# Two normalisations of a routed audio layer: square root on ScalarE and reciprocal on VectorE instead of GpSimd's power

## The chip, the cores and the metric

The kernel runs on one core of a Trainium2 chip. A core has five engines with a list of instructions each: TensorE (PE, with its weight loads shown apart as PEld), VectorE (DVE), ScalarE (ACT), GpSimd (POOL) and SyncE (SP, which here only issues transfers). They wait for each other by semaphores. The metric is the time of one execution on the device in microseconds (us), taken as the median of several runs. All data are 32-bit floats unless a line says otherwise.

## The reference: what is computed

32 sequences of 125 positions with 64 channels go through three parts. The first is a convolution of 9 taps to 128 channels (117 positions remain), scaled by the norm of its window, then tanh, a bias and relu; call the result h. The second is a linear attention with decay over the positions, added to h. The third is a mixture of experts: each token goes to the 2 best of 8 experts, each of which is a network of spline layers. The attention and the experts each start with a normalisation without weights:

```
def _layernorm(x, axis=-1, eps=1e-05):
    m = jnp.mean(x, axis=axis, keepdims=True)
    v = jnp.var(x, axis=axis, keepdims=True)
    return (x - m) / jnp.sqrt(v + eps)
...
h = _L0_tok_ref(x, L0_tok_kernel, L0_tok_bias)
h = h + _L0_attn_ref(_layernorm(h, axis=-1), ...)
h = h + _L0_ffn_ref(_layernorm(h, axis=-1), ...)
```

The change concerns these two normalisations, called the first and the second below.

## The kernel before, in words

The kernel has two parts. In the **group part** the 32 sequences go in 8 groups of 4 (`NG`, `GB`), with the 117 positions on the partitions and four sequences side by side. In the **tile part** the 7488 routed token rows (3744 tokens, two experts each) go in 66 tiles of 128 through the experts; it starts when the last row lies in the DRAM buffer `routed`.

The group part is a pipeline written out by hand: a loop over `it` from 0 to 9 on every engine, in which each engine does its share of group `it` (conv, tanh, first normalisation), of group `it - 1` (attention, second statistics) and of group `it - 2` (second normalisation, gate, choice of experts); GpSimd sends the rows of group `it - 3`. Each engine takes its list in the order in which it is written, so an instruction that waits holds up all that stands behind it.

A group's first normalisation goes like this. VectorE makes statistics of `h` (L722), gathers mean and variance (`dve_moments1`, L733) and adds the epsilon (`ve1`, L738). GpSimd raises that to the power -1/2 (`pool_rstd1`, L624), VectorE makes `shift1` = -mean x rstd (`dve_shift1`, L748), and ScalarE writes `xn` = h x rstd + shift (`act_xn`, L532, one instruction for each of the four sequences). TensorE transposes xn (L395), ScalarE copies the result out of PSUM (`act_xnT`, L544), and TensorE makes k and q from it (L406, L411). Between the transposes and L406 stand ten matmuls of the next group's conv (L381), as long as there is a next group. Then come x2T (L461), v (L424), the logits of the group before (L476), the scores (L435) and o (L447); VectorE takes these up as `v` (L772), `lg` (L844), `am` (L783) and `h2` (L796). The second normalisation is the same from `h2` on: L805, L816, the add at L821, the power at L635, `shift2` at L759; ScalarE writes the first half of `rows` with it (L575).

VectorE also scales the experts' 48 weight blocks in this part, five in each pass (`dve_weight`, L347, 128x1024). SyncE loads them ten ahead and stores the scaled ones to DRAM. GpSimd's list of a pass is the power of group `it - 2`, eight indirect DMAs that send the rows of group `it - 3` to `routed` (`pool_rows`, L652; they need the row numbers `pos` of L916), and the power of group `it`:

```
for it in range(NSTEP):
    pool_rstd2(pool, it - 2)
    pool_rows(pool, it - 3, 0, GB * TOPK)
    pool_rstd1(pool, it)
```

The first matmul of tile 0 needs `xr`, which is loaded from `routed` once the rows of the last three groups have landed. ScalarE uses the functions Square, Tanh, Identity, Copy, Exp, Abs and Relu, and its list holds one table load, at the start.

Of the kernel before, what the change touches and what calls it, by code (L numbers as in the profile page):

```python
# [14 lines left out]
B, L, C = 32, 125, 64  # L15
# [35 lines left out]
for _name, _n in (("ident", D), ("decay", S), ("before", S), ("ones", D), ("expert", NE),  # L51
                  ("dump", 1), ("token", B), ("tile", NT + 1), ("half", B), ("minushalf", GB),
                  ("band", S), ("b_tok", D), ("b_v", S), ("b_o", D), ("region", NE)):
    _cols[_name] = (_at, _at + _n)
    _at += _n
# [3 lines left out]
def constants():  # L59

    c = np.zeros((D, NCONST), np.float32)

    def put(name, a):
        c[:a.shape[0], _cols[name][0]:_cols[name][1]] = a

    put("ident", np.eye(D))
    s, t = np.arange(S)[:, None], np.arange(S)[None, :]
    put("decay", np.where(t > s, 0.1 * 0.9 ** np.maximum(t - 1 - s, 0), 0.0))
    put("before", (s < t).astype(np.float32))
    put("ones", np.ones((D, D)))  # L70
    put("expert", np.tile(np.arange(NE), (D, 1)))
    put("dump", TOK + np.arange(D)[:, None])
    put("token", np.arange(B)[None, :] * S + np.arange(D)[:, None])
    put("tile", np.tile(np.arange(NT + 1), (D, 1)))
    l, w = np.arange(L)[:, None], np.arange(S)[None, :]
    put("band", ((l >= w) & (l < w + K)).astype(np.float32))
    put("half", np.full((D, B), 0.5))
    put("minushalf", np.full((D, GB), -0.5))
    put("region", np.tile(np.arange(NE) * REG, (D, 1)))
    return c  # L80


def audio_tower(nc, xtok, x2, wconv, wattn, battn, wgate, wraw, wbase, consts, out):
    with ExitStack() as ctx:
# [56 lines left out]
        wsq = sb("wsq", [S, B])  # L141
        wnorm = sb("wnorm", [S, B])
# [10 lines left out]
        ve1 = [sb(f"ve1{p}", [S, GB]) for p in range(2)]  # L153
# [11 lines left out]
        ve2 = [sb(f"ve2{p}", [S, GB]) for p in range(2)]  # L165
# [44 lines left out]
        def tokens(b, n):  # L210
# [26 lines left out]
            "hb_ready", "stats1", "aggr1", "var1", "rstd1_ready", "shift1_ready", "xn_ready", "xnT_done", "xnT_ready",  # L237
            "q_done", "k_done", "v_done", "qT_ready", "kT_ready", "v_ready", "scores_done", "am_ready", "o_done", "h2_ready", "stats2", "aggr2", "var2", "rstd2_ready", "shift2_ready",
# [283 lines left out]

        def act_xn(act, g):

            if not 0 <= g < NG:
                return
            p = g % 2
            act.wait_ge(s["shift1_ready"], g + 1)
            if due(g - 1):
                act.wait_ge(s["xnT_done"], g - 1)  # L530
            for b in range(GB):
                a = nc.scalar.activation(xn[p][:, b, :], h[p][:, b, :], ACT.Identity,  # L532
                                         bias=shift1[p][:, b:b + 1], scale=rstd1[p][:, b:b + 1])
            a.then_inc(s["xn_ready"], 1)
# [80 lines left out]

        def pool_rstd1(pool, g):

            if not 0 <= g < NG:
                return
            p = g % 2  # L620
            pool.wait_ge(s["var1"], g + 1)
            if due(g - 1):
                pool.wait_ge(s["xn_ready"], g - 1)
            pool.tensor_tensor(rstd1[p][:], ve1[p][:], const("minushalf", S), ALU.pow  # L624
                               ).then_inc(s["rstd1_ready"], 1)

        def pool_rstd2(pool, g):

            if not 0 <= g < NG:
                return  # L630
            p = g % 2
            pool.wait_ge(s["var2"], g + 1)
            if due(g - 1):
                pool.wait_ge(s["x2_ready"], g - 1)
            pool.tensor_tensor(rstd2[p][:], ve2[p][:], const("minushalf", S), ALU.pow  # L635
                               ).then_inc(s["rstd2_ready"], 1)
# [88 lines left out]
        def dve_moments1(dve, g):  # L725
# [9 lines left out]
            dve.wait_ge(s["aggr1"], g + 1)  # L735
            if due(g - 1):
                dve.wait_ge(s["rstd1_ready"], g - 1)
            nc.vector.tensor_scalar(ve1[p][:], mv1[p][:, :, 1], EPS_LN, None, ALU.add).then_inc(s["var1"], 1)  # L738

        def dve_shift1(dve, g):  # L740
# [4 lines left out]
            dve.wait_ge(s["rstd1_ready"], g + 1)  # L745
            if due(g - 1):
                dve.wait_ge(s["xn_ready"], g - 1)
            nc.vector.scalar_tensor_tensor(shift1[p][:], mv1[p][:, :, 0], -1.0, rstd1[p][:], ALU.mult, ALU.mult  # L748
                                           ).then_inc(s["shift1_ready"], 1)

        def dve_shift2(dve, g):
# [56 lines left out]
        def dve_moments2(dve, g):  # L808
# [9 lines left out]
            dve.wait_ge(s["aggr2"], g + 1)  # L818
            if due(g - 1):
                dve.wait_ge(s["rstd2_ready"], g - 1)  # L820
            nc.vector.tensor_scalar(ve2[p][:], mv2[p][:, :, 1], EPS_LN, None, ALU.add).then_inc(s["var2"], 1)  # L821
# [263 lines left out]
        def _(act):  # L1085
# [3 lines left out]
            for it in range(NSTEP):  # L1089
# [8 lines left out]
                act_xn(act, it)  # L1098
# [111 lines left out]
        def _(pool):  # L1210
# [323 lines left out]
```

## Time and profile before

| | us |
|---|---|
| median of 3 runs | 1021.89 |
| lowest, highest | 1018.93, 1023.76 |
| profiled execution, its own time | 1024.15 |
| its span, first to last instruction | 1022.5 |
| busy in the span: TensorE | 941.8 (92%) |
| VectorE | 856.2 (84%) |
| ScalarE | 628.7 (61%) |
| GpSimd | 265.8 (26%) |
| TensorE's mean granted clock | 0.955 of full |

The span is that of the profiled execution; the 1.65 us that its own time has beyond it lie around the first and the last instruction. The busy shares are means over two parts with different limits: in the tile part TensorE is full, in the group part no engine is. Idle time of an engine costs nothing unless another waits for what that engine does next.

### The profile page before, as it was taken

What the parts mean: (1) busy time and instruction counts of PE and PEld (TensorE: products, weight loads), DVE (VectorE), ACT (ScalarE), POOL (GpSimd) and SP (SyncE); (2) the same over time, 40 slices, a digit from 0 to 9 for tenths busy, and PEclk for the clock granted to TensorE, in tenths of its full rate; (3) what the DMA queues carried; (4) which work ended last, traced back from release to release, by engine and by line L of the source; (5) the groups of instructions that cost most, each with busy time, mean ns of one, the idle gap of its engine ahead of it and who ended that gap; (6) DMA issues with size and microseconds to landing.
All of it is one profiled execution on the core that took longest, in us unless ns stands there. A gap on an engine that the chain in (4) does not pass through costs nothing.

```text
span 1022.5 us, 26670 instructions
## 1 busy us (share of the span) xinstructions
PE 941.8 (92%) x7970; PEld 914.7 (89%) x7970; DVE 856.2 (84%) x1813; ACT 628.7 (61%) x1467; POOL 265.8 (26%) x221
## 2 busy tenths in 40 slices
PE   6888863499999999999999999999999999999985
PEld 5676743499999999999999999999999999999974
DVE  3888887389888888888888888888888888888954
ACT  1334341486766677777776667777777666777731
POOL 2157777101112212121112212111111121212113
PEclk9797966599999999999999999999999999999999
DMA  8999995221000100000015685200000001000001
GB/s 330 368 369 374 374 377 203 71 85 32 11 11 10 12 12 10 13 10 10 10 23 182 212 254 167 57 13 10 10 10 10 10 10 12 11 11 12 6 3 11
DMA packets 57223, 95.36 MB, mean 93 GB/s; under 512 B 9256, under 2 KB 38920, under 8 KB 57064
## 3 DMA queue, kind: packets, MB, share of 16 engines
q1 hardware_dynamic: 42440, 86.56, 24.1%
q0 software_dynamic: 14752, 8.44, 6.1%
q8 instruction: 13, 0.21, 0.1%
q14 instruction: 18, 0.15, 0.0%
HBM read 267.40 MB, written 32.82 MB: 294 GB/s over the span
## 4 chain that ended last, share of the span: by engine, by line
PE 84%; DVE 5%; POOL 4%; issue 3%; DMA 2%; ACT 1%; SPq 0%; DVEq 0%; POOLq 0%
PE bank L1048 51%; PE bank L1060 26%; POOL routed L652 4%; PE bank L381 2%; PE bank L406 1%; DMA xs<-x 1%; PE bank L1037 1%; PE bank L411 1%; DMA wg<-wgate 1%; ACT xn L532 1%; PE bank L476 1%; PE bank L424 0%; DVE feat_mid L1432 0%; PE bank L435 0%; DVE feat_mid L1426 0%
## 5 line engine op out<-in xcount | busy, mean ns | idle before, releaser
L1048 PE MATMUL bank<-feat_in,wb 128*128 128x128 f32 x4752 | 544.0, 276 | 4.2 <-DVE feat_in L1386 4.2
L1048 PEld LDWEIGHTS bank<-feat_in,wb 128*128 128x128 f32 x4752 | 538.6, 193 | 4.4 <-DVE feat_in L1386 4.4
L1060 PE MATMUL bank<-wb,feat_mid 128*128 128x128 f32 x2376 | 278.4, 276 | 11.0 <-DVE feat_mid L1432 11.0
L1060 PEld LDWEIGHTS bank<-wb,feat_mid 128*128 128x128 f32 x2376 | 272.4, 193 | 11.8 <-DVE feat_mid L1432 11.8
L1233 POOL DMA_INDIRECT out<-ye,tag x66 | 124.4, 1885 | 485.6 <-ACT ye L1169 451.8
L1142 ACT ACTIVATE g<-bank 128x256 f32<-128x256 f32 x66 | 25.3, 384 | 229.8 <-PE bank L1048 229.8
L1426 DVE SCALAR_TENSOR_TENSOR feat_mid<-u_mid,p_mid 128x256 f32<-128x256 f32 x264 | 94.6, 421 | 2.3
L1110 ACT ACTIVATE dist_mid<-u_mid 128x256 f32<-128x256 f32 x264 | 87.5, 405 | 1.4 <-DVE u_mid L1394 1.4
L1241 POOL DMA_DIRECT2D tag<-routed x66 | 37.3, 566 | 187.1 <-DMA out<-ye,tag 176.0
L652 POOL DMA_INDIRECT routed<-rows,pos x64 | 79.9, 1248 | 22.8 <-issue 22.8
L1353 DVE SCALAR_TENSOR_TENSOR feat_in<-th_in,u_in 128x128 f32<-128x128 f32 x66 | 19.3, 292 | 74.1 <-PE bank L1048 74.1
L1412 DVE TENSOR_TENSOR a_mid<-a_mid,m_mid 128x1024 f32<-128x1024 f32 x66 | 80.7, 1223 | 0.5 <-ACT a_mid L1160 0.5
L1420 DVE SCALAR_TENSOR_TENSOR p_mid<-a_mid,z_mid 128x1024 f32<-128x1024 f32 x66 | 80.7, 1222 | 0.2
L1432 DVE TENSOR_TENSOR feat_mid<-p_mid,feat_mid 128x1024 f32<-128x1024 f32 x66 | 80.6, 1221 | 0.0
L1414 DVE SCALAR_TENSOR_TENSOR z_mid<-z_mid,m_mid 128x1024 f32<-128x1024 f32 x66 | 80.5, 1219 | 0.0
L1160 ACT ACTIVATE a_mid<-m_mid 128x1024 f32<-128x1024 f32 x66 | 69.2, 1049 | 8.2 <-DVE m_mid L1406 8.1
L1162 ACT ACTIVATE z_mid<-m_mid 128x1024 f32<-128x1024 f32 x66 | 69.1, 1047 | 0.0
L1153 ACT ACTIVATE dist_mid<-dist_mid 128x1024 f32<-128x1024 f32 x66 | 68.9, 1044 | 0.0
L381 PE MATMUL bank<-wc,xs 128*117 128x128 f32 (+1 forms) x320 | 53.9, 313 | 11.1 <-DMA wg<-wgate 10.1
L1110 ACT ACTIVATE dist_in<-u_in 128x128 f32<-128x128 f32 x264 | 60.0, 297 | 4.4
L381 PEld LDWEIGHTS bank<-wc,xs 128*117 128x117 f32 (+1 forms) x320 | 45.3, 205 | 16.8 <-DMA wg<-wgate 10.1
L1380 DVE SCALAR_TENSOR_TENSOR feat_in<-u_in,p_in 128x128 f32<-128x128 f32 x264 | 58.9, 287 | 0.1
(134 smaller groups left out, 958.7 us busy)
## 6 DMA issues: line engine op xcount, KB each, us to landing
wb<-w_scaled SPq DMA_DIRECT2D x390, 512.0 KB
wst<-wraw SPq DMA_DIRECT2D x48, 576.0 KB, 7.9
wb<-wbase SPq DMA_DIRECT2D x396, 64.0 KB
w_scaled<-wst SPq DMA_DIRECT2D x42, 512.0 KB, 8.1
xr<-routed SPq DMA_DIRECT2D x66, 64.0 KB, 1.8
xs<-x SPq DMA_DIRECT2D x8, 250.0 KB, 6.3
out<-h SPq DMA_DIRECT2D x8, 234.0 KB
tag<-routed POOLq DMA_DIRECT2D x66, 1.0 KB, 2.0
```

What stands on the lines that cost most here:

```text
L381: mm = pe.matmul(conv_ps[p][:, b, :], xs[p][0:n, b * L + 2 * j:b * L + 2 * j + S], wc[0:n, j * D:(j + 1) * D], start=(j == 0), stop=(j == ...
L652: pool.indirect_dma_start(routed, bass.IndirectOffsetOnAxis(pos[g % 3][:, i:i + 1], 0), rows[g % 3][:, i // TOPK, i % TOPK, :], None).then ...
L1048: mm = pe.matmul(hid_ps[p][k // 2][:, k % 2, :], wb[k][:, c, :], feat_in[p][:, c, :], start=(c == 0), stop=(c == KC - 1))
L1060: mm = pe.matmul(y_ps[p], feat_mid[p][:, c, f, :], wb[4 + f][:, c, :], start=(f == 0 and c == 0), stop=(f == 1 and c == KC - 1))
L1110: a = nc.scalar.activation(dist[:, i], u[:], ACT.Abs, scale=2.0 / H_GRID, bias=1.0 / H_GRID - (i + 1))
L1160: nc.scalar.activation(a2_mid[:], m_mid[:], ACT.Square, scale=ROOT_HALF, bias=2 * ROOT_HALF).then_inc(s["a2_mid_ready"], 1)
L1233: pool.indirect_dma_start(out, bass.IndirectOffsetOnAxis(tag[p][:, 1:2].bitcast(I32), 0), ye[p][:], None, compute_op=ALU.add).then_inc(s[" ...
L1412: nc.vector.tensor_tensor(a2_mid[:], a2_mid[:], m_mid[:], ALU.mult).then_inc(s["x_mid_ready"], 1)
L1414: nc.vector.scalar_tensor_tensor(z2_mid[:], z2_mid[:], -1.0, m_mid[:], ALU.mult, ALU.mult).then_inc(s["y_mid_ready"], 1)
L1420: nc.vector.scalar_tensor_tensor(p_mid[:], a2_mid[:], 2.0 / 3.0, z2_mid[:], ALU.add, ALU.min).then_inc(s["p_mid_ready"], 1)
L1426: a = nc.vector.scalar_tensor_tensor(feat_mid[p][:, i], u_mid[p][:], left_of(i), p_mid[:, i], ALU.is_lt, ALU.mult)
L1432: nc.vector.tensor_tensor(feat_mid[p][:, NP:NB], p_mid[:], feat_mid[p][:, 0:NP], ALU.subtract).then_inc(s["feat_mid_ready"], 1)
```

## The change

Both powers leave GpSimd, and with them the adds of the epsilon on VectorE (`ve1`, `ve2`). In their place ScalarE takes the square root of variance plus epsilon in one instruction (the epsilon is its bias), and VectorE makes the reciprocal directly ahead of `shift1` and `shift2`. Sqrt needs another table than the other functions in ScalarE's list, so the change places the loads by hand: one ahead of the roots of a pass and one behind them, each forced by an activation on one column whose result (`unread`) nobody reads. GpSimd's list of a pass keeps the row DMAs alone.

```diff
+        def act_sd1(act, g):
...
+            p = g % 2
+            act.wait_ge(s["aggr1"], g + 1)
+            if due(g - 1):
+                act.wait_ge(s["rstd1_ready"], g - 1)
+            nc.scalar.activation(sd1[p][:], mv1[p][:, :, 1], ACT.Sqrt, bias=EPS_LN).then_inc(s["sd1_ready"], 1)
...
+        def act_table(act, at, f):
+
+
+            nc.scalar.activation(unread[:, at:at + 1], const("ones", S)[:, 0:1], f)
...
-            pool.tensor_tensor(rstd1[p][:], ve1[p][:], const("minushalf", S), ALU.pow
-                               ).then_inc(s["rstd1_ready"], 1)
...
             i.then_inc(s["aggr1"], 1)
-            dve.wait_ge(s["aggr1"], g + 1)
-            if due(g - 1):
-                dve.wait_ge(s["rstd1_ready"], g - 1)
-            nc.vector.tensor_scalar(ve1[p][:], mv1[p][:, :, 1], EPS_LN, None, ALU.add).then_inc(s["var1"], 1)
 
         def dve_shift1(dve, g):
...
+            dve.wait_ge(s["sd1_ready"], g + 1)
+            if due(g - 1):
+                dve.wait_ge(s["xn_ready"], g - 1)
+            nc.vector.reciprocal(rstd1[p][:], sd1[p][:]).then_inc(s["rstd1_ready"], 1)
             dve.wait_ge(s["rstd1_ready"], g + 1)
-            if due(g - 1):
-                dve.wait_ge(s["xn_ready"], g - 1)
             nc.vector.scalar_tensor_tensor(shift1[p][:], mv1[p][:, :, 0], -1.0, rstd1[p][:], ALU.mult, ALU.mult
                                            ).then_inc(s["shift1_ready"], 1)
...
                 act_x2_again(act, it - 2)
-                act_xn(act, it)
+                if it <= NG:
+                    act_table(act, 2 * it, ACT.Sqrt)
+                    act_sd1(act, it)
+                    act_xn(act, it)
+                    act_sd2(act, it - 1)
+                    act_table(act, 2 * it + 1, ACT.Tanh)
...
             for it in range(NSTEP):
-                pool_rstd2(pool, it - 2)
                 pool_rows(pool, it - 3, 0, GB * TOPK)
-                pool_rstd1(pool, it)
```

`act_sd2`, `dve_shift2` and `dve_moments2` are written or changed in the same way for the second normalisation. The line numbers of the changed kernel differ a little from those of the kernel before.

ScalarE's list in the middle of the group part, from the gate's exponential (`e`) to the first half of `rows`, before; `rows<-rows` is the copy `act_x2_again`:

```order
L606 ACTIVATE e<-dlg 117x4
L585 ACTIVATE rows<-rows 117x4x128
L532 ACTIVATE xn<-h,shift,rstd 117x128 x4
L544 ACTIVATE xnT<-bank 128x468
L575 ACTIVATE rows<-h,shift,rstd 117x128 x4
```

The same place now; `sd` is a root, the first of the first normalisation and the second of the second:

```order
L633 ACTIVATE e<-dlg 117x4
L612 ACTIVATE rows<-rows 117x4x128
L548 ACT_TABLE_LOAD
L548 ACTIVATE unread<-cst 117x1
L532 ACTIVATE sd<-mv 117x4
L559 ACTIVATE xn<-h,shift,rstd 117x128 x4
L543 ACTIVATE sd<-mv 117x4
L548 ACT_TABLE_LOAD
L548 ACTIVATE unread<-cst 117x1
L571 ACTIVATE xnT<-bank 128x468
L602 ACTIVATE rows<-h,shift,rstd 117x128 x4
```

Six instructions have come in: load, forcing activation and root ahead of `xn`; root, load and forcing activation between `xn` and `xnT`.

VectorE's list at the same place, from the first variance to the second, before (`h<-bank` is h2, `e<-e` the first step of the gate):

```order
L733 BN_AGGR mv<-st 117x2 x4
L738 TENSOR_SCALAR ve<-mv 117x4
L796 TENSOR_TENSOR h<-bank,hb 117x512
L805 BN_STATS st<-h 117x6 x4
L748 SCALAR_TENSOR_TENSOR shift<-mv,rstd 117x4
L816 BN_AGGR mv<-st 117x2 x4
L821 TENSOR_SCALAR ve<-mv 117x4
L896 TENSOR_SCALAR e<-e 117x4
```

The same place now:

```order
L738 BN_AGGR mv<-st 117x2 x4
L801 TENSOR_TENSOR h<-bank,hb 117x512
L810 BN_STATS st<-h 117x6 x4
L749 RECIPROCAL rstd<-sd 117x4
L751 SCALAR_TENSOR_TENSOR shift<-mv,rstd 117x4
L821 BN_AGGR mv<-st 117x2 x4
L897 TENSOR_SCALAR e<-e 117x4
```

The two adds are gone, and a reciprocal stands directly ahead of `shift`, which so depends on the instruction before it. The second reciprocal stands likewise directly ahead of `shift2`, between the first and the other four weight blocks of the pass.

## Rows read from the trace of the kernel before

**Rows 1.** The page, part 4: the chain that ended last, by line.

```profile
PE bank L1048 51%; PE bank L1060 26%; POOL routed L652 4%; PE bank L381 2%; PE bank L406 1%; DMA xs<-x 1%; PE bank L1037 1%; PE bank L411 1%; DMA wg<-wgate 1%; ACT xn L532 1%; PE bank L476 1%; PE bank L424 0%; DVE feat_mid L1432 0%; PE bank L435 0%; DVE feat_mid L1426 0%
```

**Rows 2.** Windows of the group part: busy time of PE, its clock, DMA share, GB/s.

```profile
78.00:80.00 2.00, 2.00 (x10) 0.50 1.02 405
114.00:116.00 2.00, 2.00 (x12) 1.00 1.01 391
```

**Rows 3.** Waits of VectorE in the group part: us in total, times, longest.

```profile
DVE lg L844 <- PE bank L476: 6.2, 4, 1.6
DVE shift L748 <- POOL rstd L624: 4.8, 4, 1.3
```

**Rows 4.** Timeline of VectorE, shift1: start, us, line, out<-in, idle before.

```profile
59.72 0.15 DVE L748 SCALAR_TENSOR_TENSOR shift<-mv,rstd 117x4 f32<-117x4 f32 x1
...
76.05 0.16 DVE L748 SCALAR_TENSOR_TENSOR shift<-mv,rstd 117x4 f32<-117x4 f32 x1 [1.34 <-POOL rstd L624]
...
127.84 0.16 DVE L748 SCALAR_TENSOR_TENSOR shift<-mv,rstd 117x4 f32<-117x4 f32 x1 [1.34 <-POOL rstd L624]
...
144.08 0.16 DVE L748 SCALAR_TENSOR_TENSOR shift<-mv,rstd 117x4 f32<-117x4 f32 x1 [0.97 <-POOL rstd L624]
```

**Rows 5.** Timeline of VectorE and GpSimd in step 3, ahead of shift1 at 76.05.

```profile
72.94 0.17 DVE L738 TENSOR_SCALAR ve<-mv 117x4 f32<-117x4 f32 x1
...
73.11 0.69 DVE L796 TENSOR_TENSOR h<-bank,hb 117x512 f32<-117x512 f32 x1
...
73.97 0.97 POOL L652 DMA_INDIRECT routed<-rows,pos  x1 [0.31 <-issue]
...
74.97 1.05 POOL L624 TENSOR_TENSOR rstd<-ve,cst 117x4 f32<-117x4 f32 x1
```

**Rows 6.** Timeline of VectorE and GpSimd at the group part's end.

```profile
159.79 0.22 DVE L916 TENSOR_REDUCE pos<-placek 117x8 int32<-117x64 f32 x1
...
160.94 1.12 POOL L652 DMA_INDIRECT routed<-rows,pos  x1 [0.63 <-issue]
...
172.75 0.98 POOL L652 DMA_INDIRECT routed<-rows,pos  x1 [0.72 <-issue]
```

**Rows 7.** Timeline of VectorE: small operations one behind the other.

```profile
94.44 0.17 DVE L821 TENSOR_SCALAR ve<-mv 117x4 f32<-117x4 f32 x1
94.52 0.16 DVE L896 TENSOR_SCALAR e<-e 117x4 f32<-117x4 f32 x1
94.72 0.18 DVE L898 RECIPROCAL rows<-e 117x4 f32<-117x4 f32 x1
```

**Rows 8.** Timeline of ScalarE, start of the kernel.

```profile
5.85 1.28 ACT L504 ACT_TABLE_LOAD   x1 [5.85 <-DMA xt<-xtok]
10.04 2.00 ACT L504 ACTIVATE xt<-xt 125x512 f32<-125x512 f32 x2 [2.91 <-DMA wg<-wgate]
```

**Rows 9.** Timeline of ScalarE and TensorE in steps 3, 5 and 7.

```profile
59.90 1.65 ACT L532 ACTIVATE xn<-h,shift,rstd 117x128 f32<-117x128 f32 x4 [3.35 <-DVE shift L748]
...
63.43 1.05 PE L406 MATMUL bank<-xnT,wa 128*128 128x468 f32 x2
...
94.02 1.65 ACT L532 ACTIVATE xn<-h,shift,rstd 117x128 f32<-117x128 f32 x4 [3.45 <-DVE shift L748]
...
99.11 1.93 PE L406 MATMUL bank<-xnT,wa 128*128 128x468 f32 x2
...
128.03 1.65 ACT L532 ACTIVATE xn<-h,shift,rstd 117x128 f32<-117x128 f32 x4 [4.93 <-DVE shift L748]
...
131.42 1.93 PE L406 MATMUL bank<-xnT,wa 128*128 128x468 f32 x2 [0.65 <-ACT xnT L544]
```

**Rows 10.** Timeline of TensorE: the transposes of xn, with the idle time before.

```profile
77.95 1.04 PE L395 MATMUL bank<-cst,xn 117*128 117x117 f32 x4 [3.13 <-ACT xn L532]
...
95.72 1.04 PE L395 MATMUL bank<-cst,xn 117*128 117x117 f32 x4 [1.49 <-ACT xn L532]
...
113.36 0.62 PE L395 MATMUL bank<-cst,xn 117*128 117x117 f32 x4 [1.71 <-ACT xn L532]
```

More of the change, by code:

```diff
@@ L51 @@
 for _name, _n in (("ident", D), ("decay", S), ("before", S), ("ones", D), ("expert", NE),
-                  ("dump", 1), ("token", B), ("tile", NT + 1), ("half", B), ("minushalf", GB),
+                  ("dump", 1), ("token", B), ("tile", NT + 1), ("half", B),
                   ("band", S), ("b_tok", D), ("b_v", S), ("b_o", D), ("region", NE)):
@@ L77, in constants @@
     put("half", np.full((D, B), 0.5))
-    put("minushalf", np.full((D, GB), -0.5))
     put("region", np.tile(np.arange(NE) * REG, (D, 1)))
@@ L141, in audio_tower @@
         wsq = sb("wsq", [S, B])
+        unread = sb("unread", [S, 2 * NSTEP])
         wnorm = sb("wnorm", [S, B])
@@ L152, in audio_tower @@
         mv1 = [sb(f"mv1{p}", [S, GB, 2]) for p in range(2)]
-        ve1 = [sb(f"ve1{p}", [S, GB]) for p in range(2)]
+        sd1 = [sb(f"sd1{p}", [S, GB]) for p in range(2)]
         rstd1 = [sb(f"rstd1{p}", [S, GB]) for p in range(2)]
@@ L164, in audio_tower @@
         mv2 = [sb(f"mv2{p}", [S, GB, 2]) for p in range(2)]
-        ve2 = [sb(f"ve2{p}", [S, GB]) for p in range(2)]
+        sd2 = [sb(f"sd2{p}", [S, GB]) for p in range(2)]
         rstd2 = [sb(f"rstd2{p}", [S, GB]) for p in range(2)]
@@ L236, in audio_tower @@
             "wnorm_eps", "winv_ready", "wscale_ready", "wvo_done", "wvo_ready", "bvo_ready", "conv_done", "tanh_done", "y_biased", "h_ready",
-            "hb_ready", "stats1", "aggr1", "var1", "rstd1_ready", "shift1_ready", "xn_ready", "xnT_done", "xnT_ready",
-            "q_done", "k_done", "v_done", "qT_ready", "kT_ready", "v_ready", "scores_done", "am_ready", "o_done", "h2_ready", "stats2", "aggr2", "var2", "rstd2_ready", "shift2_ready",
+            "hb_ready", "stats1", "aggr1", "sd1_ready", "rstd1_ready", "shift1_ready", "xn_ready", "xnT_done", "xnT_ready",
+            "q_done", "k_done", "v_done", "qT_ready", "kT_ready", "v_ready", "scores_done", "am_ready", "o_done", "h2_ready", "stats2", "aggr2", "sd2_ready", "rstd2_ready", "shift2_ready",
             "x2_ready", "x2_copied", "ids_ready", "x2T_done", "x2T_ready", "logits_done", "lg_ready",
@@ L521, in act_tanh, with act_sd2 @@
             a.then_inc(s["tanh_done"], 1)
+        def act_sd1(act, g):
+            if not 0 <= g < NG:
+                return
+            p = g % 2
[3 more added lines that the diff above has]
+            nc.scalar.activation(sd1[p][:], mv1[p][:, :, 1], ACT.Sqrt, bias=EPS_LN).then_inc(s["sd1_ready"], 1)
+        def act_sd2(act, g):
+            if not 0 <= g < NG:
+                return
+            p = g % 2
+            act.wait_ge(s["aggr2"], g + 1)
+            if due(g - 1):
+                act.wait_ge(s["rstd2_ready"], g - 1)
+            nc.scalar.activation(sd2[p][:], mv2[p][:, :, 1], ACT.Sqrt, bias=EPS_LN).then_inc(s["sd2_ready"], 1)
+        def act_table(act, at, f):
+            nc.scalar.activation(unread[:, at:at + 1], const("ones", S)[:, 0:1], f)
         def act_xn(act, g):
@@ L614, in pool_wnorm @@
                                    ).then_inc(s["wnorm_ready"], 1)
[L616 to L621, printed above, removed]
-            if due(g - 1):
-                pool.wait_ge(s["xn_ready"], g - 1)
-            pool.tensor_tensor(rstd1[p][:], ve1[p][:], const("minushalf", S), ALU.pow
-                               ).then_inc(s["rstd1_ready"], 1)
[L627 to L632, printed above, removed]
-            if due(g - 1):
-                pool.wait_ge(s["x2_ready"], g - 1)
-            pool.tensor_tensor(rstd2[p][:], ve2[p][:], const("minushalf", S), ALU.pow
-                               ).then_inc(s["rstd2_ready"], 1)
         def pool_rows(pool, g, first_one, last_one):
@@ L734, in dve_moments1 @@
             i.then_inc(s["aggr1"], 1)
-            dve.wait_ge(s["aggr1"], g + 1)
-            if due(g - 1):
-                dve.wait_ge(s["rstd1_ready"], g - 1)
-            nc.vector.tensor_scalar(ve1[p][:], mv1[p][:, :, 1], EPS_LN, None, ALU.add).then_inc(s["var1"], 1)
         def dve_shift1(dve, g):
@@ L744, in dve_shift1 @@
             p = g % 2
-            dve.wait_ge(s["rstd1_ready"], g + 1)
+            dve.wait_ge(s["sd1_ready"], g + 1)
             if due(g - 1):
                 dve.wait_ge(s["xn_ready"], g - 1)
+            nc.vector.reciprocal(rstd1[p][:], sd1[p][:]).then_inc(s["rstd1_ready"], 1)
+            dve.wait_ge(s["rstd1_ready"], g + 1)
             nc.vector.scalar_tensor_tensor(shift1[p][:], mv1[p][:, :, 0], -1.0, rstd1[p][:], ALU.mult, ALU.mult
@@ L755, in dve_shift2 @@
             p = g % 2
-            dve.wait_ge(s["rstd2_ready"], g + 1)
+            dve.wait_ge(s["sd2_ready"], g + 1)
             if due(g - 1):
                 dve.wait_ge(s["x2_ready"], g - 1)
+            nc.vector.reciprocal(rstd2[p][:], sd2[p][:]).then_inc(s["rstd2_ready"], 1)
+            dve.wait_ge(s["rstd2_ready"], g + 1)
             nc.vector.scalar_tensor_tensor(shift2[p][:], mv2[p][:, :, 0], -1.0, rstd2[p][:], ALU.mult, ALU.mult
@@ L817, in dve_moments2 @@
             i.then_inc(s["aggr2"], 1)
[L818 to L821, printed above, removed]
         def dve_ids(dve, g):
```

## The prediction

> **What bounds the kernel now.** I read the chain of waits first: 77% of it are two lines of the tile loop, L1048 and L1060, which the change does not touch [rows 1]. That loop starts after about 190 us and is full of matmuls, so it moves only if the group part ahead of it ends earlier or later. In the group part I looked at windows next: the DMA engines are full there (share 1.02, 1.01), and TensorE's clock stands at one of its two levels or the other while matmuls run [rows 2]. VectorE never waits for a weight block, though, so the full DMA engines are not yet what ends a wait. Its waits name TensorE (lg, 1.6 us at most, four times) and GpSimd's first power, 4.8 us in four waits [rows 3].
>
> The loop over groups is a ring: xn on ScalarE, transposes and matmuls on TensorE, VectorE's work up to shift1, xn again. I call step n the time from shift1 of group n-1 to shift1 of group n, read from VectorE's timeline [rows 4]. Step 3 lasts 76.05 - 59.72 = 16.3 us, step 7 144.08 - 127.84 = 16.2, and 4 to 6 together 51.8. Of these 4 and 5 start at half clock and 6 at full clock, like step 3; so 6 is taken as 16.3, and 4 and 5 as 17.7 each. In steps 3 and 6 shift1 waits 1.34 us for the power, in step 7 0.97. The reason stands in step 3: the variance's add starts at 72.94 us, but GpSimd is still issuing the eight row DMAs of an earlier group; the last runs from 73.97 to 74.94, and only then comes the power, 1.05 us [rows 5].
>
> **What goes.** All 16 powers leave GpSimd, but only three waits lie on the path: 1.34 + 1.34 + 0.97 = 3.65 us off. The fourth, in step 0 (the rest of the 4.8), I count as nothing, since the chain of waits goes through the load of xs there [rows 1], which the next conv needs whatever came before. With the power gone, VectorE is late next in steps 3 and 6, TensorE in the others. The row DMAs of the last two groups end the group part, but the power is not what they wait for: group 6's start at 160.94, 0.93 us after VectorE's pos is written at 160.01, and group 7's at 172.75, 0.72 us after group 6's last [rows 6]. I count nothing there.
>
> **What VectorE pays.** The reciprocal of 117x4 takes 0.18 us, the removed add 0.17, so its busy time stays; what counts is the spacing. Reciprocal and shift depend on each other, and such a pair starts 0.20 us apart (94.52, 94.72); the removed second add holds its follower back by 0.08 (94.44, 94.52) [rows 7], the first by 0.17 (72.94, 73.11) [rows 5]. So +0.03 in each of steps 2 to 7, 0.2 in all. For the second normalisation +0.12 where VectorE binds (steps 3 and 6) and once in the last group, 0.4. In step 1 the first add's going buys nothing, since h2 waits for TensorE there, and the whole 0.20 stays. Together +0.8 us.
>
> **What ScalarE pays.** In each step two roots, two table loads, and two one-column activations that force the loads. The nearest row for a root is an xn, 1.65 us for four of 117x128, which bounds it from above at 0.49; the smallest operations of these rows take 0.16 to 0.18, and I take 0.2 for each root and each forced one. For a load the trace has one, 1.28 us. Its successor starts 4.19 us after the load's start, at the moment when parameters land, which is what the profile blames [rows 8]. So a switch holds ScalarE between 1.28 and 4.19 us; I take 1.28, since the row gives another reason for the rest.
>
> The load for the root stands where ScalarE waits for shift1, 3.45 us between the copy and xn at 94.02 [rows 9]. Load, forced one and root need 1.7 of it. The variance is there some 1.8 us before VectorE could do shift1 (72.94 against 76.05 - 1.34), so the root (0.2) is out some 1.5 us before the reciprocal wants it: price 0.
>
> The load back stands between xn and xnT, on the ring. From the start of xn: 1.55 to the next start, 0.2 root, 1.28 load, 0.1 until the forced one lets go, 0.56 xnT, 0.05 to the matmul, so L406 can start 3.74 us after xn. Before, it starts 3.53 us after it in the step that begins at 59.72 (with full clock; step 6 is like it), 5.09 in step 5 (4 the same), 3.39 in step 7 (8 the same) [rows 9]. Up to step 6 ten conv matmuls between the transposes and L406 are the cover, slower at half clock: nothing is lost in 4 and 5. In 3 and 6 it is 0 to 0.21 each, as VectorE waited for no matmul there; I take half, 0.2 in all. In 7 and 8 no conv is left: 0.35 each, 0.7, in full, because VectorE waits for TensorE in both. The second root starts behind xn, with its variance long there, and behind its reciprocal VectorE has weight blocks to scale: no wait. What follows xnT moves up to 0.4 us and is needed later than that. Together +0.9 us.
>
> **The sum.** -3.65 + 0.8 + 0.9 = -1.95 us. Against the profiled execution: 1024.15 - 1.95 = 1022.2 us (1.65 of it around the span). That execution lies 2.3 us above the median of the runs shown, so for the median I forecast 1021.89 - 1.95 = 1019.9 us. About 0.5% (5 us) is what a measurement of this kernel can tell from no change; this is inside it.
>
> The page "ScalarE: Activation LUTs" of the Trainium skill, under "What ACT_TABLE_LOAD costs", puts a switch at about 1283 ns for the load and 1380 ns for a drain; under "Table sets: the hidden batching unit" it tells authors to do all calls of one set together, which this order does not. The load's row agrees with the first figure; no run here shows the second.
>
> **Rivals.**
> 1. *A switch holds ScalarE longer than the load's own row.* For: the trace shows nothing that follows a load at once. Against: the profile names the parameters. It decides between xn and L406, from 1.1 us for a switch in steps 3 and 6 on (cover used up), from 2.6 in 4 and 5. At twice the row, 2.57 us, L406 can start 5.03 us after xn: +1.4 more in 3 and 6 each, nothing in 4 and 5, +1.29 in 7 and 8 each, and about 1 in step 2, whose conv I place between the two kinds: +6.4, so 1026.3 us, slower than before by 4.4. At 4.19 us the same count gives some 17, and the root comes 1.5 us late in six steps: 1046 us. (By the 2.66 us of the skill's page the estimate is 1026 to 1027.)
> 2. *TensorE keeps its full clock in step 4 or 5.* It sat idle 3.13 us ahead of the transposes at 77.95 and they ran at half clock (1.04 us for four); after 1.71 us, at 113.36, at full clock (0.62) [rows 10]. Without the wait step 4's gap is about 1.8. A full-clock step without the wait is 16.3 - 1.34 = 15.0 us against 17.7: -2.7 each, 1017.2 us for one, 1014.5 for both. Against: at 95.72 a gap of 1.49 was enough for half clock.
> 3. *Half clock comes to step 3 or 6 instead,* by the same uneven gaps: +2.7, 1022.6 us, and the change seems to do nothing. Full DMA engines would do as much, if blocks wanted earlier had to wait for them.
>
> **How the numbers follow.** Forecast 0.42 (own range 1018 to 1022), rival 1 0.16 (0.02 of it at the upper end), rival 2 0.24 (0.08 for both steps), rival 3 0.18. Faster by over 0.5%, below 1016.8: rival 2 with both steps, half of its single case, a little of the forecast, 0.19. Slower by over 0.5%, above 1027.0: half of rival 1, 0.08. Within: 0.73. The range goes from rival 2's lower case to rival 1's first, 1014.5 to 1026.5 us.
>
> **What would show it.** Right: shift1 waits for nothing of GpSimd's; each load takes 1.28 us with the next activation directly behind; xnT starts about 3.1 us after xn; steps at full clock last 15.1 us; L406 stands 3.74 us behind xn in steps 7 and 8. Wrong: ScalarE idle behind a load (rival 1), VectorE waiting at a reciprocal, half clock in other steps than 4, 5, 7 and 8 (rivals 2, 3), or VectorE waiting for a weight block.

## The result, and the profile after

The changed kernel takes 1014.72 us (median of 6 runs, 1012.29 to 1016.76); the kernel before, in 6 runs, 1022.6 (1018.93 to 1023.76). The ratio is 0.9929, 95% interval 0.9914 to 0.9945: 7 us faster, a little beyond the 0.5% that can be told from no change. In a later session (e8 below) it was 0.9939 (0.9916 to 0.9962). Forecast were 1019.9 us, 2 us faster, with 0.19 for a gain of over 0.5%; the time lies at the lower edge of the range. So the sign was right, the likeliest case was not, and the question is where the other 5 us come from.

The profiled execution of after takes 1014.35 us, its span 1012.5 (before: 1022.5). First the chain of waits by line:

```profile
PE bank L1049 52%; PE bank L1061 26%; PE bank L381 2%; PE bank L406 1%; POOL routed L657 1%; ACT xn L559 1%; DMA xs<-x 1%; PE bank L411 1%; PE bank L1038 1%; PE bank L476 1%; PE bank L424 1%; DVE wst L347 1%; PE bank L435 1%; DVE st L810 1%; DMA wg<-wgate 1%
```

The two lines of the tile loop are as before [rows 1], but GpSimd's row DMAs (L652 then, L657 now) have gone from 4% to 1%, some 30 us of the chain. That is the first hint: what went was more than three short waits. VectorE's waits in the group part (us in total, times, longest):

```profile
DVE lg L845 <- PE bank L476: 5.4, 4, 1.6
...
DVE rstd L749 <- ACT sd L532: 0.3, 1, 0.3
```

The wait for TensorE stays, the 4.8 us for GpSimd [rows 3] have gone, and the root costs 0.27 us once, in step 0. VectorE's timeline of shift1, groups 2 to 7 (start, us, line, tiles):

```profile
57.12 0.16 DVE L751 SCALAR_TENSOR_TENSOR shift<-mv,rstd 117x4 f32<-117x4 f32 x1
...
73.34 0.16 DVE L751 SCALAR_TENSOR_TENSOR shift<-mv,rstd 117x4 f32<-117x4 f32 x1
...
88.19 0.17 DVE L751 SCALAR_TENSOR_TENSOR shift<-mv,rstd 117x4 f32<-117x4 f32 x1
...
104.40 0.16 DVE L751 SCALAR_TENSOR_TENSOR shift<-mv,rstd 117x4 f32<-117x4 f32 x1
...
119.25 0.16 DVE L751 SCALAR_TENSOR_TENSOR shift<-mv,rstd 117x4 f32<-117x4 f32 x1
...
135.28 0.16 DVE L751 SCALAR_TENSOR_TENSOR shift<-mv,rstd 117x4 f32<-117x4 f32 x1
```

From these the steps, beside those of before (its [rows 4] and the shift1 between them, at 93.84 and 111.48):

| step | 3 | 4 | 5 | 6 | 7 | sum |
|---|---|---|---|---|---|---|
| before, us | 16.33 | 17.79 | 17.64 | 16.36 | 16.24 | 84.36 |
| after, us | 16.22 | 14.85 | 16.21 | 14.85 | 16.03 | 78.16 |

Steps 3 to 7 are 6.2 us shorter together, and 4.4 of them lie in steps 4 and 5, where shift1 waited for nothing before. Up to shift1 of group 2 another 2.6 go (59.72 [rows 4], now 57.12): 0.8 in step 0, and 1.4 in step 1, where TensorE's half clock lasts from 30 to 37 us in before and from 29 to 33 in after. Behind shift1 of group 7 go 0.7; from the first tile's first matmul on (194.56, now 185.07) the two executions last the same within about half a microsecond. Windows of after, one behind the transposes of steps 4 to 7 each (busy time of PE, PEld, DVE, ACT, POOL; then TensorE's granted clock, DMA share, GB/s):

```profile
76.00:78.00 2.00, 1.84 (x11) 1.30 (x10) 1.97 (x5) 1.99 (x6) 1.70 (x2) 1.00 1.05 414
92.00:94.00 2.00, 2.00 (x4) 1.18 (x5) 2.00 (x3) 2.00 (x7) 1.39 (x3) 0.50 1.02 388
107.00:109.00 2.00, 1.84 (x12) 1.32 (x11) 1.97 (x5) 1.99 (x6) 1.70 (x2) 1.00 1.03 386
122.00:124.00 2.00, 0.80 (x1) 0.50 (x2) 1.97 (x5) 1.99 (x6) 1.70 (x2) 0.50 1.06 391
```

Steps 4 and 6 run at the upper level throughout (1.00, that is 2.4 GHz) and last 14.85 us; step 5 has one stretch at 0.50, the lower level (1.2 GHz), and lasts 16.21. In before, steps 4 and 5 begin with a half-clock stretch about twice as long (77 to 85 and 94 to 102 us) and last 17.7. So there are three lengths: 14.85, 16.2 and 17.7. But 16.3 in before is not the second of them: steps 3 and 6 were at full clock. Nor are there fewer steps with a half-clock stretch: of steps 3 to 7 it is three in before (4, 5, 7) and three in after (3, 5, 7), two of them half as long.

Now the engine that the forecast looked at only where something waited for it. GpSimd in before, from the first power of group 5 (L624) to that of group 7, and then what VectorE does beside its first row DMAs:

```profile
110.02 1.04 POOL L624 TENSOR_TENSOR rstd<-ve,cst 117x4 f32<-117x4 f32 x1 [0.93 <-DVE ve L738]
112.33 1.01 POOL L635 TENSOR_TENSOR rstd<-ve,cst 117x4 f32<-117x4 f32 x1 [1.27 <-DVE ve L821]
114.06 1.71 POOL L652 DMA_INDIRECT routed<-rows,pos  x1 [0.72 <-issue]
116.08 1.98 POOL L652 DMA_INDIRECT routed<-rows,pos  x1 [0.30 <-issue]
118.36 1.97 POOL L652 DMA_INDIRECT routed<-rows,pos  x1 [0.30 <-issue]
120.63 0.98 POOL L652 DMA_INDIRECT routed<-rows,pos  x1 [0.30 <-issue]
...
126.75 1.05 POOL L624 TENSOR_TENSOR rstd<-ve,cst 117x4 f32<-117x4 f32 x1
128.58 1.01 POOL L635 TENSOR_TENSOR rstd<-ve,cst 117x4 f32<-117x4 f32 x1 [0.78 <-DVE ve L821]
...
142.99 1.05 POOL L624 TENSOR_TENSOR rstd<-ve,cst 117x4 f32<-117x4 f32 x1
```

```profile
113.64 1.22 DVE L347 TENSOR_TENSOR wst<-wst 128x1024 f32<-128x1024 f32 x1
...
114.84 4.63 DVE L347 TENSOR_TENSOR wst<-wst 128x1024 f32<-128x1024 f32 x4
```

From the power at 126.75 to the next at 142.99 are 16.24 us, which is step 7. In them the trace has GpSimd waiting once for another engine, 0.78 us for the second variance, and VectorE can make that variance only after shift1, that is after the first power. The rest is its own list: two powers, 0.7 us ahead of the first row DMA, and, from 114.06 to 126.75 in the pass ahead, 12.7 us for eight row DMAs, with 0.3 us between one and the next that counts as no work. The next power comes only behind them, and shift1 only behind that power. So read, GpSimd's pass in before is a ring of its own, 16.24 us long, and from step 3 on, where rows are sent, no step can be shorter with this list, whatever the clock; e11 below tests it. In after:

```profile
101.66 0.97 POOL L657 DMA_INDIRECT routed<-rows,pos  x1 [0.30 <-issue]
106.62 1.68 POOL L657 DMA_INDIRECT routed<-rows,pos  x1 [3.99 <-DVE pos L917]
```

Here GpSimd, between the rows of one pass and the next, waits 3.99 us for the row numbers: it has become an engine that the steps do not wait for.

### The profile page after: what moved, and what is told of

Same layout as the page of the kernel before. It is cut to its first block, busy times and chain, and to the rows that moved or that the text cites. A ratio compares the mean times of both kernels' runs of the same rounds, so it can differ in the third digit from the quotient of the medians.

```text
span 1012.5 us, 26694 instructions
## 1 busy us (share of the span) xinstructions
PE 936.4 (92%) x7970; PEld 910.6 (90%) x7970; DVE 854.7 (84%) x1813; ACT 656.2 (65%) x1519; POOL 244.8 (24%) x205
## 4 chain that ended last, share of the span: by engine, by line
PE 86%; DVE 7%; ACT 2%; DMA 2%; issue 2%; POOL 1%; SPq 0%; DVEq 0%; POOLq 0%; ACTq 0%
PE bank L1049 52%; PE bank L1061 26%; PE bank L381 2%; PE bank L406 1%; POOL routed L657 1%; ACT xn L559 1%; DMA xs<-x 1%; PE bank L411 1%; PE bank L1038 1%; PE bank L476 1%; PE bank L424 1%; DVE wst L347 1%; PE bank L435 1%; DVE st L810 1%; DMA wg<-wgate 1%
## 5 line engine op out<-in xcount | busy, mean ns | idle before, releaser
L657 POOL DMA_INDIRECT routed<-rows,pos x64 | 76.8, 1200 | 75.9 <-issue 55.7
L381 PEld LDWEIGHTS bank<-wc,xs 128*117 128x117 f32 (+1 forms) x320 | 43.9, 200 | 16.5 <-DMA wg<-wgate 9.7
```

Source lines behind the costliest of these rows:

```text
L381: mm = pe.matmul(conv_ps[p][:, b, :], xs[p][0:n, b * L + 2 * j:b * L + 2 * j + S], wc[0:n, j * D:(j + 1) * D], start=(j == 0), stop=(j == ...
L657: pool.indirect_dma_start(routed, bass.IndirectOffsetOnAxis(pos[g % 3][:, i:i + 1], 0), rows[g % 3][:, i // TOPK, i % TOPK, :], None).then ...
```

## The experiments

All were timed in five rounds against the kernel before on the same chip; its median was 1020.67, 1021.26 and 1020.79 us in the three sessions (e1 to e4, e5 to e8, e9 to e12). The first theories were A, that the waits removed were half of the gain and the clock the other half, and B, that the waits alone were it. C and D, in some of the expectations, are that the root on ScalarE itself helps and that the second normalisation gives half of the gain; A2, from e9 on, is that in before two limits lie side by side, the power behind the rows and the half clock.

**e1_split, e5_split2, e9_split3: the waits go, the powers stay on GpSimd.** In before, a pass's row DMAs are cut and powers are put between them; in e1 the first power only:

```
 for it in range(NSTEP):
-    pool_rstd2(pool, it - 2)
-    pool_rows(pool, it - 3, 0, GB * TOPK)
+    cut = 6 if it < NG else GB * TOPK      # e9: 5 if it <= NG
+    pool_rows(pool, it - 3, 0, cut)
     pool_rstd1(pool, it)
+    pool_rstd2(pool, it - 1)
+    pool_rows(pool, it - 3, cut, GB * TOPK)
```

> The kernel before, with both powers left on GpSimd, but the first power put ahead of the last two of the eight row DMAs. So shift1 no longer waits for row DMAs, and ScalarE and VectorE have nothing added. Theory A (the wait and the clock: without the wait TensorE's idle time ahead of xn's transposes is shorter, and fewer steps run at half clock): as fast as the change or a little faster, 1013 to 1016 us, no wait for GpSimd at shift1 in steps 3, 6 and 7, and long gaps of 3.1 us ahead of the transposes gone up to step 6. Theory B (the wait alone is worth its 3.65 us, the rest of the gain comes from the shorter chain over ScalarE and VectorE): 1018 to 1020 us.

> Before, but GpSimd issues both powers of a pass ahead of the last two row DMAs instead of behind all eight (passes up to 7). This takes away the wait at shift1 in steps 3, 6 and 7 and puts no power behind the last rows; every power still takes 1.05 us on GpSimd. Theory A (the changed kernel gained by the removed waits and, more, by the shorter gap ahead of TensorE's transposes, which leaves fewer stretches at the 1.2 GHz level): about 2.5 to 5 us below before, 1015.5 to 1018, with at least one more full-clock step than before; what stays missing against the changed kernel (1014.7) is step 0 (1.1) and the tail (0.7). Theory B (the waits alone, clock as before): 3.65 below before, 1017, and half-clock steps still in groups 4 and 5. Theory C (the root on ScalarE itself is what helps): no gain beyond 1 us, 1019.5 to 1020.7.

> Before, with both powers of a pass ahead of the last three row DMAs, in the pass behind the last group too (in the run before this one the last group's second power stood behind eight rows and cost 1.95 us at the end, and step 6 still waited 0.69). No wait at shift1 but in step 0, none at the end. Theory A2 (two bounds lie side by side in before: the power behind the rows makes every full-clock step 16.3 us, and a stretch at 1.2 GHz makes 16.2 to 17.7 of a step without the wait; taking one away leaves the other): 1018 to 1020, only a little below before. Theory B (the waits alone, 3.65): 1017 to 1017.6.

Measured: e1 1019.35 (ratio 0.9985, 0.9972 to 0.9998), e5 1020.93 (0.9998, 0.9986 to 1.001), e9 1024.1 (1.0031, 1.0011 to 1.005). The waits of 1.34 are gone in all three (waits of 0.7 come instead, one in e5 and two in e9), and at most 1.3 us is gained. A's range is missed by e1 and e5, B's by e5 and e9; e1 lies in the 1018 to 1020 that B was given there. e9 misses A2's 1018 to 1020 as well (its profiled execution, 1019.96, is one of the two fastest of seven; the others took 1023.35 to 1027.24). By time alone these three do not decide, since each has its own flaw. In e1 the second power stands behind the last row DMAs, VectorE waits 0.94 us for it three times, and TensorE up to 0.71 us for the rows (L575) that ScalarE makes from it. In e5 the last group's second power stands behind eight rows and shift2 waits 1.95 us. In e9 GpSimd comes out of the loop with its rows in arrears: shift1 of group 7 to the first tile's matmul is 53.3 us against 50.5 in before. Of steps 3 to 7 in e5 and e9, those without a wait hold a half-clock stretch and last 15.6 to 17.9 us. What the cut itself does shows best in e10, where the clock does not disturb. One thing e1 does show: what a step of the old path lasts at full clock when nothing waits for the power, 14.92 us in step 3 (VectorE's shift1):

```profile
57.46 0.14 DVE L748 SCALAR_TENSOR_TENSOR shift<-mv,rstd 117x4 f32<-117x4 f32 x1
...
72.38 0.14 DVE L748 SCALAR_TENSOR_TENSOR shift<-mv,rstd 117x4 f32<-117x4 f32 x1
```

**e2_before_fill, e3_after_fill: TensorE kept busy.** Unread matmuls at the end of each TensorE pass, 16 in before (e2), 8 in after (e3):

```
                 pe_places(pe, it - 2)
+                for i in range(16):
+                    pe.matmul(bank[2][:, 0:D], const("ident"), const("ident"), start=True, stop=True)
```

> The kernel before, with 16 matmuls of 128x128 at the end of each pass of TensorE's list, whose results nobody reads. They fill the idle time ahead of xn's transposes; the wait for GpSimd's power stays. Theory A (half-clock steps are a large part of the difference): steps 4 and 5 run at full clock and last 16.3 instead of 17.7 us, so 1017 to 1020 us. Theory B (the clock is no cause): no gain or some us slower, 1022 to 1026 us, since the matmuls stand ahead of the transposes.

> The changed kernel, with 8 matmuls of 128x128 at the end of each pass of TensorE's list, whose results nobody reads. Theory A: the steps that still begin at half clock turn to full clock and last 14.9 instead of 16.1 us; up to five such steps, so 1009 to 1013 us. Theory B: 1014 to 1018 us, as the matmuls only delay the transposes.

Measured: e2 1021.95 (1.0007, 0.9998 to 1.0016), e3 1009.04 (0.988, 0.9864 to 0.9896). In both the half clock of the group's steps is nearly gone. After gains from that and before does not, but e2 is no clean test: its unread matmuls run up to the transposes (3.8 us of them from 74.34, the transposes at 78.00 with no idle time), so they hold the ring themselves. e11 repeats it with fewer.

**e4_no_loads: ScalarE's price.** After with Identity in place of both roots (the first is shown) and no table loads or one-column activations; it leaves out the square root and the epsilon.

```
-            nc.scalar.activation(sd1[p][:], mv1[p][:, :, 1], ACT.Sqrt, bias=EPS_LN)
+            nc.scalar.activation(sd1[p][:], mv1[p][:, :, 1], ACT.Identity)
...
-                    act_table(act, 2 * it, ACT.Sqrt)
-                    act_table(act, 2 * it + 1, ACT.Tanh)
```

> The changed kernel without table loads and without the activations that force them; for that the roots are replaced by Identity, so the kernel leaves out the square root. It prices the loads. By the sum of the prediction (0.2 us in steps 3 and 6 together, 0.35 each in steps 7 and 8): 0.9 us faster than the changed kernel, 1013 to 1014.5 us. If the loads cost more than that (idle time behind them, or more steps where xnT is late): 1008 to 1012 us.

Measured: 1013.2 us (0.9927, 0.991 to 0.9945). The shortest steps last 14.65 us in place of 14.85, so the loads cost about 0.2 us a step; in the whole time 1.5 us against the first measurement of after, within the spread of the runs.

**e6_first, e7_second: one normalisation alone.** The change in the first normalisation only, and in the second only (the other power stays where it was in GpSimd's list, shown here against before; both kernels keep the two table loads a pass):

```
 for it in range(NSTEP):
     pool_rstd2(pool, it - 2)                # e7: this line goes
     pool_rows(pool, it - 3, 0, GB * TOPK)
-    pool_rstd1(pool, it)                    # e7: this line stays
```

> Only the first normalisation takes its root on ScalarE and its reciprocal on VectorE; the second power stays on GpSimd, ahead of the rows. Theory A: nearly all of the gain, since all waits at shift1 go: 1014 to 1016.5; the rows start about as in before (0.9 us later than in the changed kernel), so at most 0.7 is missing. Theory D (the second normalisation's place, with rows that start earlier, gives half of the gain): 1017.5 to 1019.

> Only the second normalisation is changed; the first power stays on GpSimd behind the eight row DMAs. The rows start about 0.9 us earlier as no second power stands ahead of them, so the waits at shift1 shrink from 1.34 to about 0.4 in steps 3 and 6. Theory A: part of the gain, 1017.5 to 1020 us, step 0 still with its wait of 1.1. Theory D: half of the gain, 1016.5 to 1018. If the loads of ScalarE cost more than the wait saves: 1021 to 1023.

Measured: e6 1015.59 (0.9948, 0.9932 to 0.9964), e7 1021.95 (0.9996, 0.9981 to 1.0011). The first normalisation alone brings nearly all, the second alone nothing. In e6 the power that is left does not stand between a step's variance and its shift1, and steps 2, 4 at full clock last 14.73 and 14.85. In e7 the first power still stands behind the rows. Its profiled execution, one of its two fastest (1016.0; the others 1016.25 and then 1018 to 1024), has four of the steps 3 to 7 at 16.3, each with a half-clock stretch, and one at full clock, 15.66, with a wait of 0.28 for GpSimd. The expectation of 1017.5 to 1020 was missed; the time lies in the 1021 to 1023 that were given to loads dearer than the waits, but e4 prices the loads at 0.2 us a step, so that is not the reason.

**e8_after_again.** The changed kernel once more.

> The changed kernel once more, with a second profile. Theory A: 1013 to 1016 us, no wait at shift1, again 1.28 us for each load with the next activation right behind, steps at full clock 14.85 us; which steps run at half clock may be others than in the first profile, but fewer than in before (at most four of seven slower than 15.5 us).

Measured: 1014.72 us again. Steps 3 to 7: 16.22, 14.84, 16.22, 14.85, 16.02, the same pattern as in the first profile.

**e11_before_fill10, e12_after_fill: both kernels at full clock.** As e2 and e3, with ten unread matmuls in before and eight in after, in the passes up to the sixth (`if it < NG - 1`).

> Before with ten unread matmuls at the end of each TensorE pass up to the sixth, fewer than in the first such run, where the unread ones themselves held the transposes back. Theory A2: full clock in most steps, yet every such step stays at 16.3 us with the wait of 1.34 at shift1, so 1018 to 1021. If the clock alone set the time: 1012 or less.

> The changed kernel with eight unread matmuls at the end of TensorE's passes up to the sixth, none in the last two (there they ran at half clock and put the last transposes 2.4 us late). Expected 1006.5 to 1008.5: the 1009.0 of the run with them in all passes, less that delay, of which the half clock of the last group gives some back.

Measured: e11 1017.39 us (0.9976, 0.9965 to 0.9987), e12 1010.17 (0.9899, 0.9881 to 0.9917). Windows of e11 and then of e12 (columns as above), and VectorE's shift1 of each:

```profile
60.00:120.00 60.00, 58.17 (x437) 50.23 (x436) 53.46 (x204) 25.13 (x65) 46.93 (x38) 1.00 1.03 385
...
71.51 0.17 DVE L748 SCALAR_TENSOR_TENSOR shift<-mv,rstd 117x4 f32<-117x4 f32 x1 [0.87 <-POOL rstd L624]
...
88.02 0.16 DVE L748 SCALAR_TENSOR_TENSOR shift<-mv,rstd 117x4 f32<-117x4 f32 x1 [1.35 <-POOL rstd L624]
...
104.26 0.16 DVE L748 SCALAR_TENSOR_TENSOR shift<-mv,rstd 117x4 f32<-117x4 f32 x1 [1.19 <-POOL rstd L624]
...
120.51 0.16 DVE L748 SCALAR_TENSOR_TENSOR shift<-mv,rstd 117x4 f32<-117x4 f32 x1 [1.34 <-POOL rstd L624]
```

```profile
60.00:120.00 60.00, 58.80 (x441) 50.82 (x440) 57.77 (x222) 41.21 (x98) 40.86 (x33) 1.00 1.03 380
...
70.52 0.16 DVE L751 SCALAR_TENSOR_TENSOR shift<-mv,rstd 117x4 f32<-117x4 f32 x1
...
85.39 0.16 DVE L751 SCALAR_TENSOR_TENSOR shift<-mv,rstd 117x4 f32<-117x4 f32 x1
...
100.26 0.16 DVE L751 SCALAR_TENSOR_TENSOR shift<-mv,rstd 117x4 f32<-117x4 f32 x1
...
115.14 0.16 DVE L751 SCALAR_TENSOR_TENSOR shift<-mv,rstd 117x4 f32<-117x4 f32 x1
```

This decides. With the clock at 1.00 in both (through step 6 and into step 7), before's steps last 16.24 to 16.5 us, and shift1 waits for the power in every one of them (0.87 to 1.35 us), also in 4 and 5; after's last 14.87. That is 1.37 a step. The two kernels are 7.2 us apart at the same clock, as far as without the unread matmuls (6.5 to 7.9 by session). So the clock was not half of the gain, and theory A falls; nor was it three waits, since each of the steps 3 to 7 waits, and B falls. The 1012 or less that were named for the clock alone were not reached either. What holds is two limits side by side, as in A2: a step of before is as long as the longer of two rings, GpSimd's pass (16.24) and the ring of TensorE and VectorE (14.9 at full clock; up to step 6 about 1.4 more for a half-clock stretch, 2.8 for a long one); the change takes the first away. Two numbers were off: e11 came out under its 1018 to 1021, since it also loses before's steps of 17.7; e12 over its 1006.5 to 1008.5. And that taking one limit away alone brings only a little, as A2 also had it, does not hold: here the clock alone brings 3.4 us, and the change alone 6.5 to 7.9. With e3 at 1009.0 the two variants of after with unread matmuls aren't told apart; both are faster than either kernel without such matmuls.

**e10_split3_fill: e9 at full clock.** The kernel of e9 with the eight unread matmuls.

> The kernel of e9_split3 with unread matmuls at the end of each of TensorE's passes up to the sixth, which hold its clock at 2.4 GHz. Theory A2: both bounds gone, steps of about 15 us, 1008.5 to 1011.5, as the changed kernel with such matmuls (1009.0) plus step 0 (1.1) and less ScalarE's loads. If the root on ScalarE itself were what helps: 1014 or more.

Measured: 1016.87 us (0.9962, 0.9949 to 0.9974); the expected 1008.5 to 1011.5 was far off, and the time lies in the 1014 or more that were given to the root on ScalarE itself as the cause. The trace gives another reason. GpSimd and VectorE's shift1 in its steps 5 and 6:

```profile
101.05 1.05 POOL L624 TENSOR_TENSOR rstd<-ve,cst 117x4 f32<-117x4 f32 x1
102.86 1.01 POOL L635 TENSOR_TENSOR rstd<-ve,cst 117x4 f32<-117x4 f32 x1 [0.77 <-DVE ve L821]
104.08 1.08 POOL L652 DMA_INDIRECT routed<-rows,pos  x1 [0.21 <-issue]
...
116.59 1.06 POOL L624 TENSOR_TENSOR rstd<-ve,cst 117x4 f32<-117x4 f32 x1
```

```profile
102.12 0.16 DVE L748 SCALAR_TENSOR_TENSOR shift<-mv,rstd 117x4 f32<-117x4 f32 x1 [0.56 <-POOL rstd L624]
...
117.68 0.16 DVE L748 SCALAR_TENSOR_TENSOR shift<-mv,rstd 117x4 f32<-117x4 f32 x1 [0.69 <-POOL rstd L624]
```

From power to power are 15.54 us, and again GpSimd waits only 0.77 of them for another engine: its list is full wherever in it the powers stand. Moving them shortens the ring from 16.24 to 15.56 a step, and the rows left in arrears give 3.3 us back at the end (shift1 of group 7 to the first tile's matmul 53.4 us, against 50.1 in e11). So A2 had the limit right and its reason too narrow: it is the whole pass, not the place of the power behind the rows. That reading came after the run; e6 bears it out, where one power alone left GpSimd: its pass in the full-clock step 4 takes 14.70 us from power to power (72.20 to 86.90), 0.31 of it waiting, and the step 14.85. What frees the steps in these runs is taking the work off GpSimd, not moving it in its list; whether another engine than ScalarE would do as well was not tried.

## Why the prediction was right in its sign and short in its size

- **"Only three waits lie on the path: 3.65 us off."** This is the term that failed. The waits were read right, and all of them went. But "4 and 5 as 17.7 each" was kept for the kernel after, as if no power stood in those steps. By e11 the power is due there too: at full clock they wait 1.35 and 1.19. In before's profile it is hidden, because TensorE at half clock was later still. Steps 3 to 7 gave 6.2 us in the profiles (by the table), 7.4 at held clock (81.6 in e11, from 16.35, 16.51, 16.24, 16.25 and 16.24; 74.2 in e12). Rival 2, "TensorE keeps its full clock in step 4 or 5", named the right steps (1014.5 to 1017.2 us, chance 0.24); step 4 did run at full clock, and step 5 lost half of its half clock. That the median comes within 0.3 us of this rival's case for both steps, and so just inside the range, is luck: one of its two steps came, and step 3, which the sum has 1.34 shorter, is 0.1 shorter. TensorE's gap ahead of the transposes fell from 3.13 us [rows 10] to 1.40 in step 4, but stayed near that in step 5 (1.49, now 1.40): what decides between the two levels there is not settled by these runs.
- **"The fourth [wait], in step 0, I count as nothing."** Missed by 0.8 us in some executions, right in others. From VectorE's aggregate of group 0 to its shift1 were 1.71 us and are 0.87 (24.61 to 26.32; 24.37 to 25.24). It need not be swallowed by the load of xs: from that aggregate to shift1 of group 1 take 16.15 us in e7 and e9, where the power remains, and 15.35 in e8, e6 and e12, all without half clock in that stretch; in e8 and e6 TensorE did wait for xs, 0.96 and 0.91 us, in e7, e9 and e12 not at all. But where xs lands later, it is: in e11, with the power, and e3, without, also at full clock, TensorE takes xs up 6.0 us after that aggregate instead of 4.1 to 4.7, and the same stretch is 16.41 and 16.53.
- **VectorE +0.8, ScalarE +0.9.** Too dear together. A full-clock step was forecast at 15.1 us and is 14.85. Step 3 at full clock and without a wait takes 14.92 (e1) and 14.96 (e10) on the old path and 14.88 (e12) on the new; step 2 takes 14.62 (e9, e10) and 14.83 (e8). So the new path costs nothing in the one and 0.2 in the other. ScalarE's own part is 0.2 a step by e4, whose steps 2 and 3 last 14.60 and 14.65, above the 0.1 that was forecast for steps 3 and 6; so what VectorE was to pay is not seen, and why step 3 even gains is open. The order of events was as forecast. ScalarE at the end of step 3 of after and the start of step 4:

```profile
69.57 0.62 ACT L612 ACTIVATE rows<-rows 117x512 f32<-117x512 f32 x1
70.20 1.28 ACT L548 ACT_TABLE_LOAD   x1
71.49 0.20 ACT L548 ACTIVATE unread<-cst 117x1 f32<-117x1 f32 x1
71.76 0.21 ACT L532 ACTIVATE sd<-mv 117x4 f32<-117x4 f32 x1
73.54 1.65 ACT L559 ACTIVATE xn<-h,shift,rstd 117x128 f32<-117x128 f32 x4 [1.57 <-DVE shift L751]
75.09 0.19 ACT L543 ACTIVATE sd<-mv 117x4 f32<-117x4 f32 x1
75.30 1.28 ACT L548 ACT_TABLE_LOAD   x1
76.59 0.20 ACT L548 ACTIVATE unread<-cst 117x1 f32<-117x1 f32 x1
76.70 0.54 ACT L571 ACTIVATE xnT<-bank 128x468 f32<-128x468 f32 x1
```

The root is out at 71.97, 1.2 us before the reciprocal ahead of shift1 (73.34) wants it, xnT starts 3.16 us after xn (forecast 3.1), and L406, at 77.29, 3.75 after it (3.74), as in steps 7 and 8 (3.76 each).
- **Rival 1, a switch longer than the load's row,** did not come. The 18 loads last 1.28 us each, and the next activation starts 0.01 to 0.02 behind, as at 71.49 and 76.59; no ScalarE idle time follows one. So the 4.19 us of [rows 8] were not the load's own; the profile's reason, the parameters, stands. The page "ScalarE: Activation LUTs" of the Trainium skill ("What ACT_TABLE_LOAD costs") gives 1283 ns for the load, and the trace agrees (the mean below); the 1380 ns of drain that it adds to a switch are not in this trace. The groups of the loads and of the activations that force them (busy us, mean ns, idle us before all of them):

```profile
L548 ACT ACT_TABLE_LOAD x18 | 23.1, 1283 | 0.3
L548 ACT ACTIVATE unread<-cst 117x1 f32<-117x1 f32 x18 | 3.6, 203 | 0.2
```

- **Rival 3, half clock in other steps,** came in part: step 3 runs at half clock from 60 to 64 and keeps its 16.2 us, so it gained nothing though its wait is gone. With the half clock of steps 5 and 7 it makes most of the difference between 1014.7 and the 1010.2 of e12: steps 3 to 7 are 78.2 us here and 74.2 there.
- **"I count nothing there", the tail.** Held. From shift1 of group 7 to the first tile's matmul were 50.48 us and are 49.79; in e11 and e12, where no unread matmuls stand in the last passes, 50.12 and 50.31. The 0.7 in the profiles goes with the clock, at half level from 142 to 153 us in before and from 135 to 143 in after.

The terms as they measured at held clock: steps 3 to 7 -7.4, step 0 -0.8, the other two steps and the tail 0.1 together, in all -8.1 from the aggregate of group 0 to the first tile's matmul (162.80 in e11, 154.67 in e12), against a forecast of -1.95. The medians say -7.2. Against e3 in place of e12 (155.76) it is -7.0, as step 0 gives nothing there.

## What to carry to other kernels

Where an engine takes its list in order, add up one pass of it, with the gaps between its DMA issues, and set the sum beside the step: GpSimd was counted as busy for 26% of the span, and yet its pass was the step. A wait that shows in some steps only may stand in all of them, hidden where something slower was late; ask of each step how long it would be without its slowest part. Moving work about in a list that is full shows almost nothing (e1, e5, e9); taking it off the engine does. And before a gain is shared out between a wait and the clock, time both kernels at the same clock: here that left the distance as it was (7.2 us).

## What the runs showed of the hardware beside this

GpSimd's issue of a row DMA takes 0.97 to 0.98 us, or 1.0 to 2.0 in some of the eight. In before all 20 issues over 1.0 us (1.85 in the mean) overlap VectorE's scaling of a weight block (L347, the rows at 113.64 and 114.84 above), and none of the 44 short ones does by more than 0.3; in after 21 of 26 do, and the other five (1.43 us) begin just as it ends, 0.1 us behind the start of another operation with two inputs on VectorE (L698, 0.69 us). This is 2 to 3 us of GpSimd's pass. The second power shows the same in e1, where it falls beside a block three times: 2.12 to 2.14 us in place of 1.01, longer by nearly the block's 1.21.

```profile
90.87 2.14 POOL L635 TENSOR_TENSOR rstd<-ve,cst 117x4 f32<-117x4 f32 x1
```

```profile
90.89 1.21 DVE L347 TENSOR_TENSOR wst<-wst 128x1024 f32<-128x1024 f32 x1
```

The page "SBUF — State Buffer" of the Trainium skill ("Who interferes with whom") says that a VectorE instruction with two SBUF inputs contends with a GpSimd instruction that reads SBUF. The scaling has two such inputs, and the trace fits that; but no run took the scaling away, so it is an overlap and not a proof.

In one and the same kernel the time follows the granted clock: e7's runs go from 1016.0 us at a mean of 0.965 to 1023.8 at 0.953. The unread matmuls brought before 3.4 us and after 4.5 to 5.7. And with the clock held, VectorE is busy for 57.8 of 60 us in e12 (53.5 in e11): it is close to being the next bound of the group part, which no run tested.
